# One register load of ten node numbers per step in the block passes, and new shares of the row scatter

## The diff under test

The ten first node numbers of a step are kept one to a word in a new tile `step_i`, twelve words for each step, and VectorE fetches them into ten registers by one call. Before, two numbers were packed in one word, and a step took five loads, five masks and five shifts. The counting stage keeps the packed form. One copy of 200 numbers is added where the tile is filled. The stages' shares of the scatter go from 186, 29, 58, 30, 58, 37 and 402 tiles to 186, 23, 58, 21, 58, 34 and 420.

```diff
@@ tiles
+        step_i = sb("step_i", [1, STEPS, STEP + -STEP % 4], I32)
@@ program
         def set_nodes(dve, i):
             both = dve.value_load(set_i[0:1, i:i + 1], min_val=0, max_val=N * (PAIR_BASE + 1))
             return ((both & (PAIR_BASE - 1)).with_bounds(min_val=0, max_val=N),
                     (both >> PAIR_BITS).with_bounds(min_val=0, max_val=N))
 
+        def step_nodes(i):
+            return nc.values_load_multi_w_load_instructions(step_i[0:1, i, 0:STEP], engines=[mybir.EngineType.DVE],
+                                                            min_val=0, max_val=N)[1]
@@ keys_of_sets
             nc.vector.tensor_copy(set_i[:], set_f[:])
+            nc.vector.tensor_copy(step_i[:, :, 0:STEP], t_base[0:1, :].rearrange("p (i k) -> p i k", k=STEP))
@@ block_pass, vector
                         for i in range(STEPS):
-                            firsts = [n for m in range(STEP // 2) for n in set_nodes(dve, i * STEP // 2 + m)]
+                            firsts = step_nodes(i)
                             dve.wait_ge(multiplied, i + 1)
@@ program
-        UNTIL = (186, 215, 273, 303, 361, 398)
+        UNTIL = (186, 209, 267, 288, 346, 380)
```

## The computation

```python
def _layer(h, src, dst, norm, n_nodes, W, b, g, be):
    h = h @ W
    msg = h[src] * norm[:, None]
    h = jax.ops.segment_sum(msg, dst, num_segments=n_nodes) + b
    h = jnp.tanh(h)
    ...                      # normalize over the features
    return h * g + be
h = _layer(h, src, dst, norm, n, W0, b0, g0, be0)
h = _layer(h, src, dst, norm, n, W1, b1, g1, be1)
```

## Baseline

| | |
|---|---|
| median of three runs | 2052.1 us |
| profiled execution, its own time | 2053.44 us |
| span of its trace | 2051.8 us |
| mean granted TensorE clock | 0.909 of full speed |
| TensorE busy | 1722.7 us (84%), 18502 matmuls |
| VectorE busy | 1535.5 us (75%) |
| GpSimd busy | 1065.2 us (52%) |
| additions to `aggT` in the block passes (L1437) | 400, busy 69.4 us, idle before them 180.9 us |
| matmuls of the block passes (L1420) | 2000, busy 179.8 us, idle before them 36.7 us |
| indirect DMAs of the scatter (L1049) | 800, busy 957.3 us, from 146.6 to 1513.8 us |

### Its profile

The page is one execution under the profiler, slowest core; times in us unless marked ns, Lnnn a source line. Parts: engine busy times, 40 slices in busy tenths (PEclk is TensorE's granted clock), DMA queues, the critical chain, the costliest instruction groups (busy, mean ns, idle before and its releaser), DMA issues. The chain is left out here.

```text
span 2051.8 us, 50956 instructions
## 1 busy us (share of the span) xinstructions
PE 1722.7 (84%) x18502; PEld 1561.2 (76%) x18502; DVE 1535.5 (75%) x3770; ACT 810.7 (40%) x1703; POOL 1065.2 (52%) x997
## 2 busy tenths in 40 slices
PE   1699999999739629724999999999999549999996
PEld 0588888888639529723888888888888349999995
DVE  7988889797553353371888888888888549999992
ACT  0677777777220010022566656666555120000001
POOL 3218888888577277367777777777740200000000
PEclk9899999999769859956999999999999659999995
DMA  2757787777539348415999898999973029999980
GB/s 69 272 231 263 287 294 277 282 289 280 209 102 384 131 181 333 186 45 171 286 289 293 283 282 294 282 281 288 295 229 115 0 93 370 388 372 383 378 308 27
DMA packets 154635, 503.72 MB, mean 245 GB/s; under 512 B 32531, under 2 KB 32531, under 8 KB 142986
## 3 DMA queue, kind: packets, MB, share of 16 engines
q1 hardware_dynamic: 114084, 329.77, 47.2%
q0 software_dynamic: 32368, 106.55, 14.8%
q10 hardware_dynamic: 7920, 64.00, 8.0%
HBM read 341.59 MB, written 158.62 MB: 244 GB/s over the span
## 5 line engine op out<-in xcount | busy, mean ns | idle before, releaser
L1049 POOL DMA_INDIRECT slots<-row_stage,rows_i x800 | 957.3, 1197 | 284.1 <-issue 225.9
L2021 ACT ACTIVATE m_both<-ps,unpower 128x1536 f32<-128x1536 f32 x147 | 226.6, 1541 | 52.8 <-PE ps L1952 52.8
L1285 PE MATMUL ps<-hot_cd,hot_src 125*128 125x300 f16 (+2 forms) x800 | 222.2, 278 | 19.3 <-DVE hot_low L1147 19.0
L1965 PE MATMUL ps<-t,m_both 128*97 128x80 f32 x2350 | 234.8, 253 | 2.3 <-DVE t L2076 2.3
L2167 PE MATMUL ps<-p_hot,p_msg 128*96 128x80 f32 x2350 | 228.5, 250 | 4.5 <-DVE p_msg L2204 4.5
L1965 PEld LDWEIGHTS ps<-t,m_both 128*97 128x97 f32 x2350 | 213.2, 166 | 11.8 <-DVE t L2076 2.4
L1289 PE MATMUL ps<-hot_cd,hot_low 125*128 125x300 f16 (+2 forms) x800 | 221.7, 277 | 0.0
L1287 PE MATMUL ps<-hot_cd,hot_high 125*128 125x300 f16 (+2 forms) x800 | 221.7, 277 | 0.0
L1952 PE MATMUL ps<-store,m_sel 125*128 125x192 f16 x2350 | 220.7, 247 | 0.0
L2167 PEld LDWEIGHTS ps<-p_hot,p_msg 128*96 128x96 f32 x2350 | 212.0, 165 | 6.0 <-issue 3.7
L1952 PEld LDWEIGHTS ps<-store,m_sel 125*128 125x128 f16 x2350 | 187.4, 98 | 33.4 <-issue 33.3
(11 more groups left out here) (271 smaller groups left out, 2748.4 us busy)
## 6 DMA issues: line engine op xcount, KB each, us to landing
slots<-clear SPq DMA_DIRECT2D x147, 520.0 KB, 5.1
pairs<-slots SPq DMA_DIRECT2D x108, 520.0 KB, 6.3
row_stage<-in_edge_rows POOLq DMA_DIRECT2D x46, 1105.0 KB
m_rows<-slots SPq DMA_DIRECT2D x93, 520.0 KB
p_rows<-slots SPq DMA_DIRECT2D x93, 520.0 KB, 6.3
m_src<-src_rows SPq DMA_DIRECT2D x147, 256.0 KB
p_src<-src_rows SPq DMA_DIRECT2D x147, 256.0 KB
step_blocks<-blocks ACTq DMA_DIRECT2D x30, 1250.0 KB, 8.8
```

Of the source, the lines that this page charges most:

```text
L1049: pool.indirect_dma_start(slots, bass.IndirectOffsetOnAxis(ap=rows_i[:, j:j + 1], axis=0), row_stage[s % 2][:, k, :], None).then_inc(scatt ...
L1285: pe.matmul(window(bank), hot_src[r][:, k, :], cells, start=(k == COVER[0]), stop=(k == COVER[-1]))
L1965: mm = pe.matmul(ps[0:F1, SCATTER_BANK + s % 2, 0:WIN_PART], both[i % 3][:, k, 0, :], hot[i % 3][:, k, :], start=(c == 0), stop=(c == C - 1))
L2021: nc.scalar.activation(both[i % 3][:].rearrange("p (q g) b f -> p q (g b) f", g=2)[:, :, :, 0:F], ps[:, 0:Q, 0:4 * F].rearrange("p q (g f) ...
```

## On the chip

Faster: a run takes 0.97% less time than it did.

The changed kernel takes 2031.4 us (median of four runs, 2031.07 to 2031.87), against 2052.0 us before: a ratio of 0.9903, 95% interval 0.9886 to 0.992. It is faster by about 20 us, or 1%, not by the forecast 54.

The account below looks back on a forecast made before the run. VectorE was taken to bound the block passes, GpSimd's scatter the stages around them. Passes 32 us and shares 21 us off 2052 gave 1999 us; predicted 1998 us, range 1988 to 2018.

Parts of the forecast that it names:

- 32 us from the block passes: Two block passes: with the new load TensorE sets the pace, about 93 us a pass, 16 us less in each.
- That VectorE sets the end of a block pass: Two block passes: VectorE at 5.11 us a step, not TensorE at 4.51, sets the end, 109.3 us after TensorE's start.
- That one load of ten registers stays under 2.57 us a step: Block passes: the load replacing five loads, masks and shifts takes under 2.57 us, so TensorE sets the pace.
- That the masks and shifts are part of the 3.17 us: Block passes: VectorE's 3.17 us before the additions are five loads with their masks and shifts; additions take 1.94 us.
- The strongest way to the other side: Block passes: each register costs 0.63 us, 6.3 us a step; kernel about 2155 us; chance of slower 0.03.
- What the shares give: Three stages around the block passes: fewer scatter tiles for GpSimd save 6.1, 11.2 and 3.8 us, together 21 us.
- That the eighteen tiles moved into the gated message pass cost nothing there: Gated message pass: eighteen tiles lie beside longer work of other engines; its last loads of rows are hardly delayed.

## Afterwards

### Why the prediction was wrong, and where it was right

The measured time, 2031.4 us, lies above the range that ended at 2018. The sum had two terms, 32 us from the block passes and 21 us from the shares of the scatter. The first failed, the second was too small.

**That VectorE sets the end of a block pass** was right. Before, TensorE ran 16 steps at 4.51 us while VectorE needed 5.11 us a step, 3.17 before its ten additions and 1.94 for them, and ended its additions 109.3 us after TensorE's start.

**That one load of ten registers stays under 2.57 us a step** is the step that failed. The prediction counted five loads, masks and shifts as what goes away, and took the 3.17 us for these alone. It did not count that each loaded value comes with two instructions for its bounds. One compares the value with both bounds and the next checks the outcome, and both are called comparisons here. The change went from five loads with ten comparisons to one load with twenty, and the time before the additions rose from 3.17 to 3.90 us. The main cause of the missing gain is these twenty comparisons: with them alone left out, the kernel took 1989.3 us instead of 2031.4 (ratios to the kernel before 0.9689 and 0.9903), the passes 92.0 and 92.7 us instead of 112.6 and 113.6, and TensorE set the pace. Estimates from the runs are 0.147 us for a comparison, 0.34 us for a single load and 0.96 us for the load of ten registers: ten single loads without comparisons took 3.4 us, five with ten comparisons 3.17, one of ten registers with twenty 3.90, if nothing else is in these waits. Five words in one load with ten comparisons should then take about 2.1 us. In a run with just that the whole fitted in 2.11 us, and the kernel took 1988.2 us. By this estimate the load of ten registers alone did stay under 2.57 us; with its twenty comparisons it did not.

**That the masks and shifts are part of the 3.17 us** was wrong as well. They stood among the additions, of which ten took 1.38 us without them instead of 1.94. This gain of 0.56 us a step hid most of the loss of 0.73, so a pass grew by only 2.5 and 3.4 us.

**The strongest way to the other side**, a load that costs 0.63 us for every register, did not come: with its twenty comparisons the load took 3.90 us, not 6.3. The Trainium skill, page "Runtime: NRT & Kernel Launch", section "Instruction fetch mechanics", gives the TENSOR_LOAD that fetches registers from HBM about 200 ns a register even in bulk, so an estimated 2 us for ten. The load here reads SBUF, and the runs put it at about half of that, 0.96 us by the estimate above; by the same estimate a first register costs 0.34 us, and each further one (0.96 - 0.34) / 9 = 0.07 us.

**What the shares give** was right in its mechanism and sized too small: 28.3 us in the three stages around the passes (10.6, 13.6 and 4.1) where 21 were forecast (6.1, 11.2 and 3.8). With the shares alone the kernel took 2022.1 us, a ratio of 0.9847. The forecast compared the end of GpSimd's last scatter with that of ScalarE's last copy. It left out that the next pass began 5.4 and 3.3 us after GpSimd's end but only 0.9 us after ScalarE's: 4.5 and 2.4 us more, nearly all that was missing.

**That the eighteen tiles moved into the gated message pass cost nothing there** was right. The last scatter began 561.6 us after that pass's start before and 587.8 after, and the time from its start to the kernel's end stayed, 1099.6 and 1099.2 us.

### What to carry to other kernels

Before loads of registers are drawn together, look at the built program, not at the source: here the comparisons with bounds counted by value, the load mostly by instruction (0.96 us for ten registers, 0.34 for one), and a packed word carried two numbers at the price of one check. Packing and drawing together go well with each other: one load of five packed words, 2.1 us at most, left the checks on and made the kernel as fast as the unpacked load without any. And when a stage's last engine is taken off the end of the stage, count its handover too.

### What the runs showed of the hardware that was not expected

Register instructions among short operations of VectorE are not hidden: with five masks and five shifts among them, ten additions of 175 ns took 1.94 us instead of 1.38. The masks are instructions of their own, the shifts part of ones that are there anyway; laid to the five masks alone, it is 0.11 us each.

A stage whose end GpSimd's scatters set handed over 3.3 to 5.4 us after the last scatter's recorded end, against 0.9 us behind ScalarE's last copy in the changed kernel. But there too GpSimd's last scatter had ended only 3.0 us before each pass began (589.91 and 592.94 us, 743.96 and 747.00), so no run shows which of the two engines set that start. That part of the work of an indirect DMA goes on behind its record would fit, but was only argued.

Some waits of VectorE in the passes are 0.3 to 0.4 us longer, or a gap of that length stands inside the additions. Two such gaps, in the kernel before and in the run with the ten-register load and no comparisons:

```profile
700.03 0.89 DVE L1437 TENSOR_TENSOR aggT<-ps,aggT 96x20 f32 x5 [3.17 <-issue]
701.31 1.01 DVE L1437 TENSOR_TENSOR aggT<-ps,aggT 96x20 f32 x5 [0.40 <-DVE aggT L1437]
```

```profile
638.81 0.84 DVE L1445 TENSOR_TENSOR aggT<-ps,aggT 96x20 f32 x6 [2.97 <-PE ps L1428]
639.96 0.57 DVE L1445 TENSOR_TENSOR aggT<-ps,aggT 96x20 f32 x4 [0.31 <-DVE aggT L1445]
```

They come by number of instructions and not by time. In the built programs a step has 41 instructions on VectorE in the kernel before, 42 in the changed one and 22 without the comparisons, and the gap came in every third, every third and every sixth step. Counted between two gaps inside additions it is 128 instructions, or 256, to within two, in all five programs that differ here. The gaps cost about 2 us a pass before and after the change alike, so they are no part of the result. That this is the fetching of instructions would fit, but no run takes it apart.
